# Mean and variance of 12 of 16 blocks on ScalarE at the end of a feed-forward

## The edit

ScalarE takes the mean of blocks 0 to 11 with a copy that accumulates along the row, and the variance with a square of the difference that accumulates; the scales by 16 keep the two sums within the same form, and VectorE multiplies the 12 means by 16 at the end. The copies write to the four `y` buffers that the scatters have left. Blocks 12 to 15 stay with VectorE, whose aggregates now follow all of its sums. ScalarE takes a root of one column ahead of these passes.

```diff
     BACK = S // 2
+    ON_ACT = 3 * S // 4
 ...
+        root = lt.sb("root", [P, 1])
 ...
-        back_added = sp.sem("back_added")
+        back_added, moments, late_taken = sp.sem("back_added"), sp.sem("moments"), sp.sem("late_taken")
 ...
             pipeline(((0, cut_rows), (2, cut_hidden), (1, gelu_rows)), between)
+
+            def mean(s, n):
+                act.wait_ge(back_added, 4 * (s // 2) + 3 + s % 2)
+                wait(act, moments, n - DEEP + 1)
+                act.activation(y[n % DEEP][:], h[:, s, :], ACT.Copy, scale=1.0 / (16 * F),
+                               accum_out=stats.mv[:, s, 0:1]).then_inc(moments, 1)
+
+            def variance(s, n, mean_at):
+                act.wait_ge(moments, max(mean_at + 1, n - DEEP + 1))
+                act.activation(y[n % DEEP][:], h[:, s, :], ACT.Square, bias=stats.mv[:, s, 0:1], scale=-1.0 / 16,
+                               accum_out=stats.mv[:, s, 1:2]).then_inc(moments, 1)
+
+            act.activation(root[:], c["ident"][:, 0:1], ACT.Sqrt)
+            mean(0, 0)
+            for s in range(1, ON_ACT):
+                mean(s, 2 * s - 1)
+                variance(s - 1, 2 * s, max(0, 2 * s - 3))
+            variance(ON_ACT - 1, 2 * ON_ACT - 1, 2 * ON_ACT - 3)
 ...
-                for s in range(2 * i, 2 * i + 2):
+                for s in range(max(2 * i, ON_ACT), 2 * i + 2):
                     dve.wait_ge(back_added, 4 * i + 3 + s % 2)
-                    stats.rows(dve, s)
+                    dve.bn_stats(stats.stats[:, s, :], h[:, s, :]).then_inc(late_taken, 1)
+            for s in range(ON_ACT, S):
+                dve.wait_ge(late_taken, s - ON_ACT + 1)
+                dve.bn_aggr(stats.mv[:, s, :], stats.stats[:, s, :])
+            dve.wait_ge(moments, 2 * ON_ACT)
+            dve.tensor_single_scalar(stats.mv[:, 0:ON_ACT, 0], stats.mv[:, 0:ON_ACT, 0], 16.0, op=ALU.mult)
     sp.close()
```

## The computation

```python
def _layernorm(x, axis=-1, eps=1e-05):
    m = jnp.mean(x, axis=axis, keepdims=True)
    v = jnp.var(x, axis=axis, keepdims=True)
    return (x - m) / jnp.sqrt(v + eps)

def _L0_ffn_ref(x, gate_w, gate_b, sw1, sb1, sw2, sb2, w1, b1, w2, b2):
    ...
    probs = jax.nn.softmax(t @ gate_w + gate_b, axis=-1)
    topk_p, topk_i = jax.lax.top_k(probs, K)
    combine = jnp.zeros((T, E), t.dtype).at[jnp.arange(T)[:, None], topk_i].set(topk_p)
    ...
    routed = jnp.einsum('te,etd->td', combine, y)
    return (routed + shared).reshape(Bb, Ss, Dm)
...
h = h + _L0_ffn_ref(_layernorm(h, axis=-1), ...)
h = h + _L1_attn_ref(_layernorm(h, axis=-1), ...)
```

## Baseline

| what | before |
|---|---|
| median of three runs | 1493.1 us (1493.1 to 1493.9) |
| the profiled execution's own time | 1488.22 us |
| its span | 1486.5 us |
| VectorE busy over the span | 927.8 us (62%) |
| ScalarE busy over the span | 637.9 us (43%) |
| last read of scattered rows issued (timeline) | 587.46 us |
| such reads, issue to landing, median (`x_hi`, `x_lo`) | 5.3 us, 5.7 us |
| ScalarE's last instruction of the stage starts | 573.37 us |
| first transpose of the next stage starts | 605.92 us |

### One profiled run, no edit

One profiled execution on the slowest core, in us unless ns is written; L12 is line 12 of the kernel. 1 busy time (PEld: TensorE's weight loads), 2 busy tenths in 40 slices (PEclk: granted clock), 3 DMA queues, 4 the chain that ended last, 5 costly groups with the idle time before them and its releaser, 6 DMA issues. The chain is left out here.

```text
span 1486.5 us, 26237 instructions
## 1 busy us (share of the span) xinstructions
PE 1337.3 (90%) x9072; PEld 1162.3 (78%) x9072; DVE 927.8 (62%) x1983; ACT 637.9 (43%) x1177; POOL 492.7 (33%) x423
## 2 busy tenths in 40 slices
PE   6899999999697884589999847999999999999996
PEld 5689999998586773478887735888888888888885
DVE  4667888889786555758777875454444444445442
ACT  2344444444234441224445343554544444454542
POOL 4300000000014663400000024666655566666653
PEclk9999999999857998599999977999999999999998
DMA  4000000000133225100000052555544444444432
GB/s 135 18 9 15 9 15 8 0 1 1 61 140 103 86 86 159 52 15 1 2 2 2 1 202 58 117 107 109 113 104 101 99 99 102 103 102 100 105 53 29
DMA packets 51479, 97.45 MB, mean 66 GB/s; under 512 B 8705, under 2 KB 35842, under 8 KB 48962
## 3 DMA queue, kind: packets, MB, share of 16 engines
q0 software_dynamic: 29088, 45.91, 16.1%
q1 hardware_dynamic: 22306, 50.42, 10.4%
HBM read 68.12 MB, written 28.18 MB: 65 GB/s over the span
## 5 line engine op out<-in xcount | busy, mean ns | idle before, releaser
L1994 POOL DMA_INDIRECT out<-f_y,f_slot_i x128 | 212.0, 1656 | 184.8 <-ACT f_y L2114 157.4
L1985 POOL DMA_INDIRECT f_rows<-xn_rows,f_slot_i x128 | 138.1, 1079 | 61.2 <-issue 34.7
L2154 DVE TENSOR_TENSOR f_hid<-f_p_value,f_silu 128x512 f32<-128x512 f32 x128 | 88.2, 689 | 100.5 <-PE f_p_value L71 100.4
L71 PE MATMUL f_p_y<-f_w_hi,f_hid_hi 128*128 128x256 f32 x512 | 149.4, 292 | 0.0
L2103 ACT CAST f_hid_hi<-f_hid 128x512 fp32r<-128x512 f32 x128 | 79.4, 621 | 154.9 <-DVE f_hid L2154 154.9
L71 PE MATMUL f_p_y<-f_w_lo,f_hid_hi 128*128 128x256 f32 x512 | 143.3, 280 | 0.0
L71 PE MATMUL f_p_y<-f_w_hi,f_hid_lo 128*128 128x256 f32 x512 | 143.2, 280 | 0.0
L2159 DVE TENSOR_TENSOR f_hid_lo<-f_hid,f_hid_hi 128x512 fp32r<-128x512 f32 x128 | 88.7, 693 | 69.8 <-ACT f_hid_hi L2103 67.2
L910 POOL MEMSET f_tri_f<- 128x128 f32 x1 | 0.2, 204 | 329.3 <-POOLq L119 329.3
L71 PEld LDWEIGHTS f_p_y<-f_w_hi,f_hid_hi 128*128 128x128 f32 x512 | 96.2, 188 | 4.4 <-ACT f_y L2114 1.6
L71 PEld LDWEIGHTS f_p_y<-f_w_hi,f_hid_lo 128*128 128x128 f32 x512 | 97.0, 189 | 0.0
(11 more groups left out here) (391 smaller groups left out, 4009.3 us busy)
## 6 DMA issues: line engine op xcount, KB each, us to landing
f_w<-in_f_w SPq DMA_DIRECT2D x16, 1024.0 KB, 5.3
f_w<-in_f_w SPq DMA_DIRECT2D x16, 512.0 KB, 5.0
f_w_raw<-in_f_w SPq DMA_DIRECT2D x9, 512.0 KB, 5.3
a_w_raw<-in_a_w SPq DMA_DIRECT2D x8, 256.0 KB, 2.6
xn_rows<-f0a_ln_xn SPq DMA_DIRECT2D x4, 512.0 KB, 6.2
f_x_hi<-y_rows SPq DMA_DIRECT2D x8, 256.0 KB, 5.3
f_x_lo<-y_rows SPq DMA_DIRECT2D x8, 256.0 KB, 5.7
xn_rows<-router_ln_xn SPq DMA_DIRECT2D x4, 512.0 KB, 3.4
```

The costliest lines, as they stand in the source:

```text
L71: mm = pe.matmul(out, lhs, rhs, start=first and n == 0, stop=last and n == len(pairs) - 1)
L1985: pool.indirect_dma_start(out=rows[cc][:, q, :], out_offset=None, in_=rows_d, in_offset=slots(e, HALF * cc + q)).then_inc(rows_in[cc], 16)
L1994: pool.indirect_dma_start(out=out_rows, out_offset=slots(e, b), in_=y[cc][:, q, :], in_offset=None, compute_op=ALU.add).then_inc(added[b], 16)
L2154: dve.tensor_tensor(hid[f % 2][:], p_value[f % 2][:], silu[f % 2][:], ALU.mult)\
```

## Forecast, written ahead of the run

The prediction took VectorE to bound the kernel where the change acts, with ScalarE and TensorE idle there. Its terms, 3.7 - 0.7 + 1.0 = 4.0 us, gave 1489.1 us, range 1486.8 to 1491.8 us.

## Timing with the edit

Change in run time: -0.38%.

| what | before | changed |
|---|---|---|
| median of 19 runs | 1491.73 us | 1486.01 us |
| lowest and highest | 1488.26 to 1493.90 us | 1482.14 to 1489.94 us |
| profiled execution, own time | 1488.22 us | 1482.41 us |
| its span | 1486.5 us | 1480.7 us |
| VectorE busy | 927.8 us | 923.8 us |

The ratio to before is 0.9962, interval 0.9954 to 0.9971: the kernel is 5.7 us faster (4.3 to 6.9 us). 19 runs put the time before at 1491.73 us; the first three, from which the forecast counted, had a median of 1493.1 us.

The account below looks back on a forecast made before the run.

Parts of the forecast that it names:

- VectorE sets the end: End of the first feed-forward: sums and aggregates of six pairs leave VectorE, 4.7 us; it ends 3.7 us earlier, near 598.7 us.
- The reads don't take over: Same stretch: the last read is issued at 587.46 us and lands near 593 us, so reads don't become the limit.
- A pass on ScalarE takes 0.42 to 0.64 us: 24 passes on ScalarE from about 584.5 us end between about 595 and 600 us.
- The charge: 0.7 us taken off the gain because ScalarE might end beside VectorE or up to 1.5 us behind it.
- The upper bound: 0.64 us a pass on ScalarE: a 128x256 activation plus at most another small activation, 0.22 us, to read the accumulator.
- The table load moved into idle time is worth 1.0 us: Opening of the next stage: the root's 1.28 us load moves into idle time, so the root starts about 1.0 us sooner.
- The sum, 4.0 us, and 1489.1 us: Whole kernel: 3.7 - 0.7 + 1.0 = 4.0 us gained, giving 1489.1 us; chance 0.66 of faster by over 0.2%.
- Slower, if a pass costs 0.95 us: ScalarE would end near 607 us, 4.9 us late, kernel about 1497 us; chance of slower 0.06.
- the two terms: VectorE's earlier end, 3.7 us less 0.7 us for ScalarE, and the root's table load moved into idle time, 1.0 us.

## Afterwards

### Why the forecast was right in its mechanism, and short by a term and by its base

The kernel got faster because VectorE, the last engine to finish the first feed-forward, was rid of the sums of 12 blocks, and because the root's table load left the opening of the next stage. In the traces VectorE's stretch, from its first multiply-add to the norm's first instruction, fell by 3.88 us and the opening, from there to the first normalised block, by 1.02 us, 4.9 us together of the 5.7 us measured (4.3 to 6.9). With VectorE's sums put back beside ScalarE's passes and the early root, the gain vanished: 1.0008 of before, against 0.9966 without them on the same chip. The table load's share is shown by the traces alone: the early root alone in the kernel before measured 0.9998 (0.9985 to 1.0010).

- *VectorE sets the end, and 6 pairs x 0.79 us = 4.7 us leave it; 0.9 us comes back in the wait for the second pair's reads, and 0.2 us in the multiplication by 16: 3.7 us.* Right for the 4.7 us: less that wait, the stretch fell from 20.46 to 15.73 us, 4.73 us. The wait grew by 0.85 us, from 0.16 to 1.01 us, but that it came so near the 0.9 us is partly luck: in a second profile of the changed kernel it was 0.43 us. The multiplication (0.14 us) cost nothing in the sum, so that 3.88 us remained.
- *The reads don't take over.* Right: after the second pair VectorE never waits for one.
- *A pass on ScalarE takes 0.42 to 0.64 us, so ScalarE ends beside VectorE or up to 1.5 us behind it; 0.7 us is charged for that.* This step failed. A pass takes 0.40 us for a mean and 0.49 us for a variance with the accumulator's read in it, and ScalarE ended 2.0 us ahead of VectorE. The charge should have been zero. The upper bound added the 0.22 us of a small instruction to the 0.42 us of a row, as if the two ran one after the other; the read takes 0.188 us but overlaps both neighbours and adds 0.09 us. The charge didn't follow from the bounds either: they put ScalarE's end between 595 and 600 us, from 3.7 us ahead of VectorE's forecast 598.7 us to 1.3 us behind it, and only the late part was counted. With all 16 blocks on ScalarE the engine did become the last, 1.75 us later than with 12: the limit feared is real, but it lies between 12 and 16 blocks.
- *The table load moved into idle time is worth 1.0 us.* Right at the opening: 1.78 us fell to 0.76 us, also with the early root alone in the kernel before. None of it is given back in this pair of profiles: the first normalised block came 5.01 us earlier (605.45 to 600.44 us), the first gather of the second feed-forward 4.99 us earlier (893.70 to 888.71 us).
- *The sum, 4.0 us, and 1489.1 us.* Without the 0.7 us it would have been 4.7 us, by the trace 4.9 us. The base was off as well: the forecast counted from 1493.1 us, the median of three runs, where 19 gave 1491.73 us. One kernel's launches spread over 5.6 us before and 7.8 us after. The measured time lies 3.1 us below the forecast: 1.4 us of that is the base, 0.9 us the two terms (0.7 us of these the charge for ScalarE), and 0.8 us is in neither. The base and the terms alone reach 1486.8 us, the lower end of the range.
- *Slower, if a pass costs 0.95 us.* Didn't come about: 0.40 and 0.49 us.

What the two terms leave is 0.9 us of the 5.8 us between the two profiled spans: 0.1 us ahead of the stretch and 0.8 us in the second feed-forward's experts, 583.70 and 582.91 us, code that the change doesn't touch; in five more launches, of variants and of the changed kernel, the experts took 583.11 to 583.36 us. Other untouched stretches move by more: the attention took 288.25 and 288.27 us in these two profiles and 289.75 to 290.28 us in the other five.

The times of many launches have a remainder of the same size. The changed kernel averaged 1485.7 us in the first measure and 1485.4 us in a second, while the kernel before averaged 1491.4 us in the first and 1490.3 and 1490.5 us in two later ones on two chips, so the remainder is no larger than what the base itself moved by. Launches of one kernel also differ with TensorE's granted clock, averaged over the launch (1.00 is full speed): of 29 later launches of the kernel before, the 11 at 0.939 to 0.942 averaged 1492.2 us, the 8 at 0.946 and 0.947 averaged 1488.2 us. Five of the changed kernel's 19 launches had 0.949 or 0.950, which no other launch with a clock on record reached. That the remainder is spread between launches fits these numbers, but isn't proved: the second measure gave 0.9966, with an interval that holds both 4.9 and 5.7 us.

On the cost of a pass the Trainium skill has a formula ("ScalarE: Activation LUTs", section "What ACT_TABLE_LOAD costs"): 186 ns plus 0.833 ns a column, about 93 ns more for an operand that is a pointer, and an overlap of about 93 ns between neighbours. For 256 columns that makes an estimate of 0.40 us for the copy and 0.49 us for the square; the trace agrees, with 0.404 and 0.494 us, and the read begins 0.09 us before its pass ends. The same section of the Trainium skill puts a switch of tables at 1283 ns and a drain of 1380 ns on top; here the load took 1.28 us, in the changed kernel it began 0.02 us behind the copy before it, and the root began 0.02 us behind the load, so the trace shows the first and not the second.

### What to carry to other kernels

Work moved from the engine that ends last pays by what leaves that engine, less the waits that it had hidden (in the first pair of profiles 0.85 us of 4.73 us), and only while the engine that takes the work stays ahead: compare the two rates for each item (0.89 us a block on ScalarE, fed at 0.79 us or slower by VectorE) and the head start, and leave the last few items where they were. A table load at the opening of a stage can be drawn into an idle stretch of the stage before by a dummy of one column (here worth 1.02 us in the trace, with only copies and squares behind it). For an effect of 0.3%, take the base from as many runs as the result, and read the terms from the trace.

### What the runs showed of the hardware

The accumulator's read on ScalarE shows as an instruction of 188 ns that is half hidden beside its neighbours: the pass behind a copy (scale and bias given as numbers) starts 0.40 us after it, and behind a square (bias from SBUF) 0.49 us after it, no more than the 404 or 494 ns of the pass itself. It isn't free: two casts of 128x256 with no read between them, 0.37 and 0.38 us long, began 0.27 us apart (569.70 and 569.97 us in the kernel before with the early root). Neither copies nor squares needed a table load, behind the root's table as behind that of the gelu, and a table stays through the barrier between two stages and 28.88 us of idle time. The wait for the second pair of reads ran from 0.43 to 1.38 us in the four launches in which VectorE takes no sums of the first pair, and from 0.16 to 0.81 us in the three in which it does.
